# Gated attention stack on eight cores: local tables computed earlier, partition maximum on TensorE, local probabilities scaled on GpSimd, a new instruction order

### What is the reference?

```python
x = x + tanh(g_xattn[0]) * L0_xattn(layernorm(x), ctx)        # 16 heads of 8, rms-normed q and k, rotary
x = x + tanh(g_ffn[0])   * L0_ffn(layernorm(x))               # six local layers, below
x = x + tanh(g_xattn[1]) * L1_xattn(layernorm(x), ctx, mask)
x = x + tanh(g_ffn[1])   * L1_ffn(layernorm(x))               # 8 experts, top 2
x = x + tanh(g_xattn[2]) * L2_xattn(layernorm(x), ctx, pad)
x = x + tanh(g_ffn[2])   * L2_ffn(layernorm(x))               # 8 experts, softmax of the top 2
x = x + tanh(g_xattn[3]) * L3_xattn(layernorm(x), ctx)
x = x + tanh(g_ffn[3])   * L3_ffn(layernorm(x))               # ternary weights, xn * 128 / max|xn|

# L0_ffn, for each of 6 layers
q, k, v = split(shift_tokens(x) @ Wqkv)                       # 16 heads of 64
q, k = rope(l2norm(q) * qs, scale), rope(l2norm(k) * ks, 1 / scale)
x = softmax(8 * q @ k.T, window of 32 and the one before) @ v @ Wo + x
y = shift_tokens(x)
xn = (y - mean(y)) / sqrt(var(y) + 1e-5) * ln_g + ln_b
a, gate = split(xn @ W1 + b1)
x = (a * gelu(gate)) @ W2 + b2 + x

# L3_ffn
gamma = max(abs(xn))
y = clip(xn * 128 / gamma) @ w_q * (gamma * beta / 128)
```

### Which lines change?

The products that make the first layer's rope tables move from the start of the local block into GpSimd's program of the first cross-attention. The layer norms load their ScalarE table set only in the first norm; the two expert blocks load the exponential's set after their last GELU instead, and the local block no longer loads it at its start. The maximum over the partitions in the last block goes from a GpSimd reduction to two TensorE transposes, a VectorE row maximum and a one-column matmul with ones. In the local layers GpSimd scales all four probability tiles of a group, where VectorE had scaled two of them. The shift of the FFN's norm is multiplied through W1 by six one-column matmuls a layer and added to the biases of W1, so that the normalised tile needs a scale alone. The buffer of sums is doubled, and all stages get new times.

```diff
-def layernorm(..., warm=(0, 0)):
+def layernorm(..., warm=(0, 0), load_tables=False):
...
-            act.preload_act_table_set(EXP_AND_LN)
+            if load_tables:
+                act.preload_act_table_set(EXP_AND_LN)
 # cross_attention, GpSimd
+            if l == 0:
+                pool.wait_ge(g.rest_loaded, REST_LOADS)
+                scale_tables(g, pool, 0)
 # moe_ffn and soft_moe_ffn, ScalarE, after the GELUs
+            act.preload_act_table_set(EXP_AND_LN)
 # soft_moe_ffn, ScalarE, first line
-            act.preload_act_table_set(EXP_AND_LN)
 # quantised_ffn
-            dve.tensor_reduce(high[:, :], g.y[:, :], AX.X, ALU.max)
-            chain.link(dve.tensor_reduce(low[:, :], g.y[:, :], AX.X, ALU.min))
-            chain.link(dve.tensor_scalar(low[:, :], low[:, :], -1.0, None, ALU.mult))
-            dve.tensor_tensor(size[:, :], high[:, :], low[:, :], ALU.max).then_inc(largest, 1)
-            dve.wait_ge(all_max, 1)
-            chain.link(dve.tensor_scalar(gamma[:, :], gamma[:, :], TINY, None, ALU.max))
+            dve.tensor_reduce(high[:, :], g.y[:, :], AX.X, ALU.max).then_inc(reduced, 1)
+            dve.tensor_reduce(low[:, :], g.y[:, :], AX.X, ALU.min, negate=True).then_inc(reduced, 1)
+            dve.wait_ge(turned, 1)
+            dve.tensor_reduce(size[:, :], sizes, AX.X, ALU.max).then_inc(largest, 1)
+            dve.wait_ge(spread, 1)
+            chain.link(dve.tensor_scalar(gamma[:, :], everywhere, TINY, None, ALU.max))
...
-            pool.wait_ge(largest, 1)
-            pool.partition_all_reduce(gamma[:, :], size[:, :], P, bass.bass_isa.ReduceOp.max).then_inc(all_max, 1)
...
+            for i, side in enumerate((high, low)):
+                pe.wait_ge(reduced, i + 1)
+                mm = pe.transpose(sizes[:, i * P:(i + 1) * P], side[:, :], g.f("ident"))
+            mm.then_inc(turned, 1)
+            pe.wait_ge(largest, 1)
+            pe.matmul(everywhere, g.f("ones")[0:1, :], size[:, :], start=True, stop=True).then_inc(spread, 1)
 # timetable: every entry changes, of which
-LAYER_TIME = 310
+LAYER_TIME = 974
-    "project": (447, 463, 492, 524, 594, 633, 675, 707),
+    "project": (2205, 2256, 2350, 2493, 2586, 2673, 2823, 2867),
-    "exps": (538, 554, 601, 627, 668, 703, 747, 782),
+    "exps": (2524, 2664, 2709, 2819, 2984, 3036, 3135, 3223),
-    "normalise_probs": (581, 596, 605, 632, 712, 759, 806, 844),
+    "normalise_probs": (2561, 2572, 2726, 2818, 2953, 3014, 3040, 3065),
-    "update": (731, 890),
+    "update": (3243, 3615),
 # local block
-        self.sums, self.n2 = sb("l_sums", [P, 8, 2], F32), sb("l_n2", [P, 2, 8], F32)
+        self.sums, self.n2 = sb("l_sums", [P, 2, 8, 2], F32), sb("l_n2", [P, 2, 8], F32)
...
+def scale_tables(g, pool, d):
+    for i, name in enumerate(("lqcos", "lqsin", "lkcos", "lksin")):
+        x, n = divmod(i, 2)
+        pool.tensor_tensor(g.t.tab[d % 2][:, n, :, x, :], g.f(name, TILES * LHD).rearrange("p (t k) -> p t k", t=TILES),
+                           g.t.qkscale[:, d, i, :].unsqueeze(1).broadcast_to([P, TILES, LHD]), ALU.mult).then_inc(g.sem("l_tables"), 1)
...
             def turn_probs(N, given):
                 pe.wait_ge(p_normed, N + 1)
-                pe.wait_ge(p_scaled, N + 1)
...
+            def project_shift(d, given):
+                wf = t.wf[d % WEIGHT_SLOTS]
+                pe.wait_ge(g.part_loaded["ffn"][d % WEIGHT_SLOTS], loaded(d))
+                after(pe, mid_done, TILES * d)
+                for i in range(2 * FFC):
+                    mm = pe.matmul(shift_bank[:, i:i + 1], wf[:, i * P:(i + 1) * P], ffn_vector(d, 1), start=True, stop=True,
+                                   skip_group_check=True)
+                mm.then_inc(shift_filled, 1)
...
-                p = t.pr[:, N % 2, 0:2, :]
-                pool.tensor_tensor(p, p, t.rs[:, N % 2, 0:2].unsqueeze(2).broadcast_to([P, 2, P]), ALU.mult).then_inc(p_normed, 1)
-            pool.wait_ge(g.rest_loaded, REST_LOADS)
-            layer_tables(0)
+                p = t.pr[:, N % 2, :, :]
+                pool.tensor_tensor(p, p, t.rs[:, N % 2, :].unsqueeze(2).broadcast_to([P, 4, P]), ALU.mult).then_inc(p_normed, 1)
...
-            def scale_probs(N, given):
-                dve.wait_ge(recip_ready, N + 1)
-                p = t.pr[:, N % 2, 2:4, :]
-                dve.tensor_tensor(p, p, t.rs[:, N % 2, 2:4].unsqueeze(2).broadcast_to([P, 2, P]), ALU.mult).then_inc(p_scaled, 1)
...
+            def fold_shift(d, given):
+                dve.wait_ge(shift_filled, d + 1)
+                after(dve, gated, FFC * TILES * (d - 1))
+                dve.tensor_tensor(t.fb[:, d % 2, :], shift_bank, t.wf[d % WEIGHT_SLOTS][:, D_VEC + 2:D_VEC + 2 + 2 * FFC],
+                                  ALU.add).then_inc(folded, 1)
...
-            def scale_shift(u, given):
+            def scale(u, given):
...
-                dve.wait_ge(scaled, u + 1)
-                dve.tensor_scalar(t.xn[:, :], t.xn[:, :], ffn_vector(d, 1), None, ALU.add).then_inc(f_normed, 1)
```

More of the change, by code:

```diff
@@ L271, in _ @@
             dve.memset(g.maxima.row[:, :, :], 0.0)
-            dve.memset(g.t.sums[:, :, :], 1e-24)
+            dve.memset(g.t.sums[:, :, :, :], 1e-24)
             dve.memset(g.t.y[:, :], 0.0)
@@ L322, in sync, with layernorm @@
         pass
-def layernorm(g, use, src, outs, eps, tmp, scale=None, shift=None, sides=(), warm=(0, 0)):
+def layernorm(g, use, src, outs, eps, tmp, scale=None, shift=None, sides=(), warm=(0, 0), load_tables=False):
     nc = g.nc
@@ L988, in quantised_ffn @@
     nc = g.nc
-    high, low, size, gamma, inverse, scale = (tmp("q_" + n, [P, 1], F32) for n in ("high", "low", "size", "gamma", "inv", "scale"))
+    high, low, gamma, inverse, scale = (tmp("q_" + n, [P, 1], F32) for n in ("high", "low", "gamma", "inv", "scale"))
+    size = tmp("q_size", [1, 1], F32)
     xq = tmp("q_x", [P, SEQ], F32)
-    own, all_max = g.sem("q_own"), g.sem("q_all_max")
-    largest, scaled, clipped, filled, updated = (g.sem("q_" + n) for n in ("largest", "scaled", "clipped", "filled", "updated"))
-    out = g.ps[:, 1, 0:SEQ]
+    own, turned, spread = g.sem("q_own"), g.sem("q_turned"), g.sem("q_spread")
+    reduced, largest, scaled, clipped, filled, updated = (g.sem("q_" + n) for n in ("reduced", "largest", "scaled", "clipped", "filled", "updated"))
+    out, sizes, everywhere = g.ps[:, 1, 0:SEQ], g.ps[0:1, 2, 0:2 * P], g.ps[:, 3, 0:1]
     with nc.Block() as block:
@@ L1014, in _ @@
                                      op0=ALU.mult, op1=ALU.add).then_inc(updated, 1)
-        @block.gpsimd
-        def _(pool):
-            pool.wait_ge(largest, 1)
-            pool.partition_all_reduce(gamma[:, :], size[:, :], P, bass.bass_isa.ReduceOp.max).then_inc(all_max, 1)
         @block.tensor
         def _(pe):
+            for i, side in enumerate((high, low)):
[4 more added lines that the diff above has]
+            pe.matmul(everywhere, g.f("ones")[0:1, :], size[:, :], start=True, stop=True).then_inc(spread, 1)
             pe.wait_ge(clipped, 1)
@@ L1034 @@
 ROTATE = (slice(0, LHD // 2), slice(LHD // 2, LHD))
-LAYER_TIME = 310
+LAYER_TIME = 974
 TIMETABLE = {
-    "reload_wo": (0, 967),
-    "gather": (366, 413, 714, 761, 538, 615, 770, 843),
-    "rope": (432, 479, 502, 556, 594, 648, 672, 703),
-    "project": (447, 463, 492, 524, 594, 633, 675, 707),
[L1044 to L1059, removed]
-    "exps": (538, 554, 601, 627, 668, 703, 747, 782),
[L1061 to L1064, removed]
-    "normalise_probs": (581, 596, 605, 632, 712, 759, 806, 844),
[L1066 to L1075, removed]
-    "update": (731, 890),
-    "down": (745, 891),
-    "reload_ffn": (945, 1088),
-    "reload_qkv": (1089, 951),
@@ new lines @@
+    "gather": (-232, -80, -4, 79, 255, 407, 483, 566),
+    "reload_qkv": (63, 550),
+    "reload_wo": (354, 841),
+    "reload_ffn": (585, 1072),
+    "rotate": (2096, 2377, 2388, 2571, 2666, 2806, 2914, 2989),
+    "project": (2205, 2256, 2350, 2493, 2586, 2673, 2823, 2867),
+    "values": (2218, 2324, 2459, 2536, 2660, 2845, 2915, 3021),
+    "copy_values": (2292, 2464, 2500, 2585, 2708, 2897, 3019, 3090),
+    "square": (2296, 2374, 2494, 2579, 2680, 2776, 2873, 3028),
+    "rope": (2304, 2324, 2349, 2525, 2662, 2787, 2822, 2921),
@@ new lines @@
+    "norms": (2305, 2383, 2522, 2625, 2706, 2806, 2953, 3071),
+    "sum_squares": (2307, 2332, 2358, 2651, 2710, 2820, 2836, 3057),
+    "refine": (2327, 2356, 2431, 2680, 2790, 2831, 2920, 3104),
+    "normalise_queries": (2328, 2403, 2546, 2708, 2801, 2835, 2995, 3224),
+    "normalise_keys": (2335, 2509, 2510, 2635, 2727, 2889, 2915, 3017),
+    "minima": (2368, 2640, 2729, 2821, 2850, 3017, 3185, 3240),
+    "turn": (2371, 2494, 2553, 2732, 2827, 2897, 3004, 3095),
+    "rows": (2460, 2541, 2659, 2799, 2852, 2924, 3048, 3124),
@@ new lines @@
+    "copy_turned": (2480, 2529, 2606, 2750, 2827, 2985, 3040, 3202),
+    "exps": (2524, 2664, 2709, 2819, 2984, 3036, 3135, 3223),
```

(49 more changed lines are left out.)

### What did one profiled run look like?

How to read it: one execution, slowest core, us unless ns; L and a number is a source line. 1 busy time by engine, 2 the same in 40 slices (tenths; PEclk the granted TensorE clock), 3 DMA queues, 4 the chain that set the end, 5 groups by cost and what they waited for, 6 DMA issues and landing times. The chain is left out here.

```text
span 532.3 us, 12267 instructions; the slowest of 8 cores (518.4 to 532.3 us)
## 1 busy us (share of the span) xinstructions
PE 432.1 (81%) x4404; PEld 286.4 (54%) x4404; DVE 344.1 (65%) x900; ACT 338.7 (64%) x989; POOL 150.1 (28%) x176
## 2 busy tenths in 40 slices
PE   8796178998989898898989898877699669966960
PEld 4375035656565556566565656565347546743730
DVE  2653378788878887978888888841263545364632
ACT  1563158888887988888888878873324443564630
POOL 1000145643555364536535463520000000000000
PEclk9797669999999999999999999985699995889975
DMA  5994000000060043006001600100000000000000
GB/s 142 288 312 158 1 1 10 23 12 1 24 217 5 2 138 108 1 12 223 13 2 36 208 2 2 31 11 1 1 1 1 2 0 1 2 2 1 2 1 10
DMA packets 9227, 26.75 MB, mean 50 GB/s; under 512 B 1872, under 2 KB 5712, under 8 KB 8272
## 3 DMA queue, kind: packets, MB, share of 16 engines
q1 hardware_dynamic: 8592, 25.02, 15.0%
q10 hardware_dynamic: 576, 0.96, 0.7%
HBM read 22.69 MB, written 0.13 MB: 43 GB/s over the span
## 5 line engine op out<-in xcount | busy, mean ns | idle before, releaser
L1382 ACT ACTIVATE scratch<-banks,l_mn 128x128 f32<-128x128 f32 x192 | 67.7, 371 | 0.3 <-DVE l_mn L1498 0.3
L1438 POOL TENSOR_TENSOR scratch<-scratch 128x512 f32<-128x512 f32 x48 | 60.9, 1270 | 17.3 <-DVE scratch L1470 17.3
L1229 PE MATMUL banks<-l_wa,l_y 128*128 128x512 f32 x96 | 51.9, 623 | 15.5 <-ACT scratch L1353 9.4
L1445 POOL TENSOR_TENSOR scratch<-scratch,l_rn 128x256 f32<-128x256 f32 x48 | 38.2, 796 | 91.1 <-DVE l_rn L1488 91.1
L1450 POOL TENSOR_TENSOR scratch<-scratch,l_rs 128x256 f32<-128x256 f32 x48 | 40.2, 837 | 42.0 <-DVE l_rs L1504 42.0
L756 DVE TENSOR_REDUCE x_mrow<-banks 128x2 f32<-128x512 f32 x64 | 40.6, 685 | 12.1 <-PE banks L630 11.7
L740 ACT ACTIVATE scratch<-banks 128x512 f32<-128x512 f32 x48 | 24.8, 602 | 29.1 <-PE banks L648 15.3
L1476 DVE TENSOR_REDUCE l_sums<-scratch 128x8 f32<-128x512 f32 x48 | 32.8, 683 | 15.9 <-ACT scratch L1353 15.9
L1246 PE MATMUL banks<-cf,scratch 128*128 128x128 f32 x192 | 31.7, 288 | 13.3 <-POOL scratch L1445 7.7
L1382 ACT ACTIVATION_READ_ACCUMULATOR scratch<-banks,l_mn 128x1 f32 x192 | 40.6, 212 | 0.0
L1467 DVE TENSOR_TENSOR scratch<-banks,l_tab 128x512 f32<-128x512 f32 x48 | 33.0, 687 | 11.2 <-POOL l_tab L1431 9.2
(11 more groups left out here) (207 smaller groups left out, 978.6 us busy)
## 6 DMA issues: line engine op xcount, KB each, us to landing
l_wa<-in_wa SPq DMA_DIRECT2D x6, 1536.0 KB, 9.4
l_wf<-in_wf SPq DMA_DIRECT2D x6, 580.5 KB, 8.3
l_wa<-in_wa SPq DMA_DIRECT2D x6, 512.0 KB, 10.5
w<-in_w SPq DMA_DIRECT2D x1, 2752.0 KB, 13.4
l_vm<-scratch SPq DMA_DIRECT2D x24, 96.0 KB, 2.1
l_qkscale<-in_qkscale SPq DMA_DIRECT2D x1, 768.0 KB, 17.2
l_vm<-scratch SPq DMA_DIRECT2D x24, 32.0 KB, 1.9
cf<-in_cf ACTq DMA_DIRECT2D x1, 448.0 KB, 9.4
```

The costliest lines, as they stand in the source:

```text
L1229: pe.matmul(qk_bank, t.y[:, tile * P:(tile + 1) * P], weights(d)[:, n * BANK:(n + 1) * BANK], start=True, stop=True).then_inc(projected, 1)
L1382: ins = act.activation(t.pr[:, N % 2, x, :], r_bank[hh][:, c * P:(c + 1) * P], ACT.Exp, scale=-1.0, bias=t.mn[:, N % 2, x:x + 1], accum_ou ...
L1438: pool.tensor_tensor(qk, ta, tb, ALU.add).then_inc(rotated, 1)
L1445: pool.tensor_tensor(k, k, t.rn[:, N % 2, 4:].unsqueeze(2).broadcast_to([P, 4, LHD]), ALU.mult).then_inc(k_normed, 1)
```

### How long did it take before?

| what | value |
|---|---|
| time before, median of 3 runs | 529.3 us (529.16 to 532.17) |
| the profiled execution | 534.11 us, span of its slowest core 532.3 us |
| spans of the 8 cores in it | 518.4 to 532.3 us |
| PE (TensorE) busy | 432.1 us, 81% |
| DVE (VectorE) busy | 344.1 us, 65% |
| ACT (ScalarE) busy | 338.7 us, 64% |
| POOL (GpSimd) busy | 150.1 us, 28% |

### What did the forecast say?

The prediction saw no engine alone as the limit in the six local layers: three in-order queues feed one another. From 529.3 us it took 16 us outside the layers (9, 4, 3) and 6 us inside: 507 us, range 494 to 518 us.

### Faster or slower?

Faster: a run takes 3.1% less time than it did.

The changed kernel takes 514.0 us (median of 4 runs, 511.52 to 518.13) against 530.7 us for the kernel before, run beside it (529.16 to 532.54). The ratio is 0.969, with a 95% interval of 0.960 to 0.978: faster by 3.1%. The prediction was 507 us, with a range of 494 to 518 us.

A forecast was written before the change was run, and what follows sets the result against it.

The forecast's parts named there:

- The wait for the first tables: Before the first layer, VectorE's first rope waits 9.22 us for GpSimd's table products; running them under the first cross-attention gives -9 us.
- The partition maximum on TensorE: At the end, VectorE's 5.59 us wait for GpSimd's maximum gives way to TensorE and VectorE work under 2 us: -4 us.
- The norms: Eight of nine norms lose a 1.28 us table load that runs beside a 0.67 us centring matmul; the difference gives -3 us.
- The layers: In the six local layers, engines at 85 to 89% leave some slack to gather, capped by TensorE's share: -6 of 290 us.
- The strongest way to the other side: Longer GpSimd step and added matmuls sit on TensorE's order; layers 7% longer, +21 us, near 534 us; slower by over 1% 0.04.

### Why was the prediction right in its total and wrong in its reasons?

The measured 514 us lies inside the forecast range of 494 to 518 us, 7 us above the forecast 507 us. Two things made the kernel faster, and neither was named so. The larger: GpSimd's custom reduction left the program. That part alone, in the old kernel, gave 519.8 us (ratio 0.982), with 6.9 us less between the first projection and the first rope and about 3.8 us less in the last block. (The early tables alone, with the reduction kept, take away the same first wait, so that saving counts once.) The other: the new order of the local block, with VectorE relieved, took 6.4 us out of the stretch from the first rope to the last update, all at its end. That the sum came near is partly luck: one term gave nothing, and two came out at about their size for other reasons than the forecast gave.

**The wait for the first tables, -9 us forecast.** The size was near: the rope comes 1.1 us behind the projection instead of 8.6 us. The cause was wrong. The step took the late place of GpSimd's table products for the reason why VectorE's first rope waits. With the products put back to the late place and the reduction gone, the rope came 1.7 us behind the projection and the kernel took 512.9 us, no slower than the changed one. Before, the wait was not the products' own 1.5 us but 7.2 us between GpSimd's configuration instruction at 56.3 us and the first product at 63.5 us. The reading that should have raised doubt stands in the old trace: GpSimd was idle there with "issue" as the releaser, with nothing to wait for. Given the new maximum, the early tables are worth 0.6 us; with the reduction kept, moving them early does remove the wait, as forecast (rope 1.1 us behind the projection).

**The partition maximum on TensorE, -4 us forecast.** Right in its own place: the stretch from the last norm's centring to the last VectorE instruction went from 13.6 to 9.8 us (medians of the cores). What the forecast missed is that this part also removes the 7 us some 460 us earlier.

**The norms, -3 us forecast.** This term failed. The step took a norm to end later by what ScalarE's table load (1.28 us) lasts beyond the centring matmul (0.67 us), in all eight norms that lose the load. In four of them it doesn't: ahead of the norm's second matmul TensorE's own list has other matmuls, which run on past the square that the load delays. From the centring matmul to VectorE's product these four take the same time in both kernels: 3.40, 4.32, 3.61 and 3.40 us (medians of the cores). One of them in the kernel before, core 5:

```profile
407.44 1.28 ACT L351 ACT_TABLE_LOAD   x1 [6.31 <-PEq L598]
...
408.74 0.39 ACT L353 ACTIVATE ln_sq<-banks 128x256 f32<-128x256 f32 x1
408.85 0.61 PE L390 MATMUL banks<-w,ctxT 128*128 128x128 f32 x4
...
409.29 0.60 PE L341 MATMUL banks<-ln_sq,cf 128*128 128x256 f32 x2
```

The second matmul (L341) follows the projections of the context (L390) without a wait of TensorE for ScalarE. Of the other four norms one gains 0.55 us (3.38 to 2.83 us), the last two 0.28 and 0.03 us, and the one ahead of the last cross-attention gets 0.78 us longer. Behind the local block only 2.2 us came in all, though the maximum alone is worth 3.8 us there. The last cross-attention, with its norm, grew from 30.2 to 32.8 us (medians). In windows of core 5 (busy us and count of PE, PEld, DVE, ACT, POOL, then the granted clock), in the kernel before from that norm on:

```profile
468.00:473.00 5.00, 3.66 (x15) 1.74 (x16) 0.77 (x2) 2.56 (x4) 0.00 (x0) 1.00 0.00 0
473.00:478.00 5.00, 2.87 (x22) 1.78 (x23) 3.28 (x6) 2.96 (x6) 0.92 (x1) 1.00 0.01 2
```

and in the changed kernel:

```profile
455.00:460.00 5.00, 4.80 (x14) 2.13 (x14) 0.42 (x1) 1.28 (x3) 0.00 (x0) 0.66 0.00 0
460.00:465.00 5.00, 2.77 (x21) 1.84 (x22) 3.06 (x6) 2.96 (x6) 0.92 (x1) 1.00 0.00 2
465.00:470.00 5.00, 5.00 (x20) 2.09 (x21) 2.56 (x6) 0.00 (x0) 0.00 (x0) 0.66 0.01 3
```

The granted clock was 1.00 throughout and is now 0.66 in two of three stretches, so partly at 1.2 instead of 2.4 GHz. The instructions show it, the centring matmul and seven warm matmuls (which only keep TensorE busy), in the timeline of core 5 before:

```profile
468.67 0.67 PE L336 MATMUL banks<-x,cf 128*128 128x256 f32 x2 [1.81 <-PEq L891]
...
477.61 1.68 PE L148 MATMUL banks<-warm 128*128 128x512 bf16 x7
```

and after:

```profile
454.86 1.01 PE L336 MATMUL banks<-x,cf 128*128 128x256 f32 x2 [2.11 <-PEq L896]
...
464.85 2.77 PE L148 MATMUL banks<-warm 128*128 128x512 bf16 x7
```

With the old norms and the new maximum this stage stayed at 30.2 us on six of eight cores. In both kernels the clock falls in the expert block ahead (0.75 between 463 and 468 us before, 0.82 and 0.84 between 445 and 455 us after) and comes back before that block ends. Then TensorE stands idle up to the norm's centring matmul, 1.81 us before and 2.11 us after; before, the clock stays at 1.00, after, it falls again (1.00 between 452 and 454 us, 0.50 between 456 and 458 us). The median of this stage is 32.8 us in all six kernels without the loads, also with the tables late, the old order, half the scaling on VectorE, the sums left out or the reduction kept, so none of these brought it. Two cores of the kernel that kept the reduction had a clock of 1.00 through the stage, and took 29.7 us without the loads. That the loads' removal lets the clock fall is argued; no run changed the norms alone.

**The layers, -6 us forecast.** The size was right, by luck, and the mechanism wrong. The step said that engines 85 to 89% busy leave slack which the relief and the order gather. A steady layer takes 48.6 us before and after, so nothing was gathered there. The 6.4 us come from the end: the new order has the second tile's update 18.9 us behind the first's and 29.7 us ahead of the next, where they were even (24.8 and 23.8 us). After the last layer only the short step is left, 13 to 15 us instead of 20 to 24 us; the start of the block gives back about 1 us. With the old order and the new operations the local block took 307.9 us, as before (308.0); with the new order and half the scaling on VectorE 307.1 us; with both new 301.7 us. Each alone is worth under 1 us, the pair 6 us.

**Where VectorE's relief went.** Some of it turned into longer small instructions. VectorE's groups between 140 and 338 us (busy us, mean ns), before, the scaling first:

```profile
L1510 DVE TENSOR_TENSOR scratch<-scratch,l_rs 128x256 f32<-128x256 f32 x33 | 22.7, 688 | 1.1
...
L1484 DVE SCALAR_TENSOR_TENSOR l_nw<-l_rn 128x8 f32<-128x8 f32 x33 | 6.7, 204 | 0.6
...
L1486 DVE TENSOR_TENSOR l_nw<-l_nw,l_n 128x8 f32<-128x8 f32 x32 | 5.3, 167 | 1.1
```

and after:

```profile
L1508 DVE SCALAR_TENSOR_TENSOR l_nw<-l_rn 128x8 f32<-128x8 f32 x33 | 12.7, 384 | 3.7 <-ACT l_rn L1396 3.7
L1510 DVE TENSOR_TENSOR l_nw<-l_nw,l_n 128x8 f32<-128x8 f32 x33 | 9.9, 300 | 1.1
```

Of the 22.7 us shed, 10.6 us came back in two instructions of eight columns, which now meet GpSimd's work more often: over all cores 40 of 768 ran beside a GpSimd tensor instruction before (0.47 us in the mean), 144 of 768 after (1.09 us), and none of the others took longer than 0.17 us. Most of the rest is idle time, so other engines hold VectorE up; which waits close the loop of a layer, no run shows. Leaving out the row sums took 2.2 us a layer from ScalarE's busy time and shortened the layer by 1.1 us.

**The strongest way to the other side**, TensorE waiting for the longer scaling and 7% longer layers, did not come: the scaling takes 1.10 us and the layer its old 48.6 us.

### What carries over to other kernels?

When an engine is idle ahead of its first instruction and the profile names nothing that it waits for, the place of that instruction is not yet the reason; look also for a custom instruction elsewhere in the program. Before a load or a read is counted as won, look in the timeline whether the next instruction waits for it, or for its own engine's list. Judge a new order by the period of a steady layer and by the start and end apart: two orders with one period can differ by several microseconds in the end alone. Relief of one engine in a loop of several is worth what the period shows, not what the busy time sheds.

### What did the runs show of the hardware?

One custom GpSimd reduction in the last block goes with a delay of 7.2 us (6.9 to 7.3 us on the eight cores) at the configuration instruction ahead of GpSimd's first tensor product, some 460 us earlier; in the two programs without it and with the product in the same place 0.1 us pass there. A later configuration instruction in the kernel before (383.4 us) was followed by its work at 384.8 us, as soon as its input was there. Why the first one pays is open; no run shows what passes there. The Trainium skill, "GPSIMD Engine Reference", section 2.1 "Instruction dispatch", puts about 6 us on the first call to a freshly loaded GpSimd kernel. The trace is near it at the reduction: 6.3 us pass from its configuration instruction (520.3 to 526.6 us), 5.6 to 6.3 us over the cores. The page's figure leaves out the wait for the input; without that wait 4.4 to 5.2 us pass here, less than the page says, and the measurement decides. The 7.2 us at the first tables are of like size, but no run shows that the same passes there.

A VectorE instruction of eight columns that reads two tensors from SBUF can last as long as the GpSimd instruction beside it. In the timeline of the changed kernel:

```profile
67.00 1.27 POOL L1463 TENSOR_TENSOR scratch<-scratch 128x512 f32<-128x512 f32 x1 [1.67 <-DVE scratch L1493]
67.03 1.27 DVE L1510 TENSOR_TENSOR l_nw<-l_nw,l_n 128x8 f32<-128x8 f32 x1
```

With no GpSimd instruction beside it, it takes 0.17 us (62.81 us in the same trace). The halves of the rope that read PSUM keep their 413 ns in both kernels. The Trainium skill, "GPSIMD Engine Reference", section 1 "Specifications", says that GpSimd shares its SBUF interfaces with VectorE and that VectorE's instructions with two SBUF inputs contend for them; the trace agrees, with 1.27 us against 0.17 us.
